# Second-layer linear attention: query projection, gate projections and the first tiles' attention in another order

## The edit

The second query half is projected, and split by ScalarE and VectorE, between the sixth and the seventh tile of keys. The second pair's first gate projection, and the second one of the first pair, are listed ahead of the last `accumulate`; the last gate projection follows it. The high state's products of the first pair, and one of the second pair, are listed ahead of the wait for the low state. The first pair's two tiles lie in two banks (0 and `T1`), and each tile has a signal of its own; the second pair's tiles share one wait.

```diff
+        def attended_tile(t):
+            return ps[:, (0, T1)[t], 0:D] if t < PT else tiles_of(2)[:, t - PT, :]
...
-                dst = tiles_of((0, 2)[pair])[:, t, m * P:(m + 1) * P]
+                dst = attended_tile(pair * PT + t)[:, m * P:(m + 1) * P]
...
-            def attend_hi(pair):
-                for t in range(PT):
-                    attend(pair, t, 0, ql, stateh, start=t == 0)
-                    attend(pair, t, 0, qh, stateh)
-                if pair == 0:
-                    pe.wait_ge(S["c_qhi"], 2)
-                for t in range(PT):
-                    attend(pair, t, 1, qh, stateh)
-
-            def attend_lo(pair):
-                for t in range(PT):
-                    for m in range(KC):
-                        attend(pair, t, m, qh, statel)
-
-            def attend_last(pair):
-
-                for t in range(PT):
-                    last = attend(pair, t, 1, ql, stateh, stop=t == PT - 1)
+            def attend_hi(pair, t, m):
+                attend(pair, t, m, ql, stateh, start=m == 0 and (pair == 0 or t == 0))
+                attend(pair, t, m, qh, stateh)
+
+            def attend_lo(pair, t):
+                for m in range(KC):
+                    last = attend(pair, t, m, qh, statel, stop=m == KC - 1)
                 last.then_inc(S["c_o"], 1)
...
             accumulate(4)
+            q_projection(1)
             pe.wait_ge(S["f_lo"], FCC + 4)
             kv(6)
             accumulate(5)
             kv(7)
             accumulate(6)
-            q_projection(1)
-            accumulate(7)
             u_projection(0, 1)
-            pe.wait_ge(S["c_qlo"], 1)
-            pe.wait_ge(S["c_sthi"], 1)
-            attend_hi(0)
-            pe.wait_ge(S["c_stlo"], 1)
-            attend_lo(0)
-            pe.wait_ge(S["c_qlo"], 2)
-            attend_last(0)
-            attend_hi(1)
-            attend_lo(1)
-            pe.wait_ge(S["c_qlo"], 3)
-            attend_last(1)
             pe.wait_ge(S["u_added"], UB + 4)
             u_projection(1, 0)
+            accumulate(7)
             u_projection(1, 1)
+            pe.wait_ge(S["c_qlo"], 2)
+            pe.wait_ge(S["c_sthi"], 1)
+            for t in range(PT):
+                for m in range(KC):
+                    attend_hi(0, t, m)
+            attend_hi(1, 0, 0)
+            pe.wait_ge(S["c_stlo"], 1)
+            attend_lo(0, 0)
+            attend_lo(0, 1)
+            attend_hi(1, 0, 1)
+            attend_lo(1, 0)
+            for m in range(KC):
+                attend_hi(1, 1, m)
+            attend_lo(1, 1)
             output_turn(0)
             output_turn(1)
...
             kv_hi(5)
+            q_hi(1)
             kv_hi(6)
             kv_hi(7)
-            q_hi(1)
             u_gate(0)
...
             def attended(pair):
-                act.wait_ge(S["c_o"], pair + 1)
                 for t in (pair * PT, pair * PT + 1):
-                    act.activation(sq[:, t, :], tiles_of((0, 2)[pair])[:, t % PT, :], ACT.Square).then_inc(S["c_sq"], 1)
+                    act.wait_ge(S["c_o"], t + 1 if pair == 0 else GT)
+                    act.activation(sq[:, t, :], attended_tile(t), ACT.Square).then_inc(S["c_sq"], 1)
                 for t in (pair * PT, pair * PT + 1):
-                    act.activation(obuf[:, t, :], tiles_of((0, 2)[pair])[:, t % PT, :], ACT.Copy) \
+                    act.activation(obuf[:, t, :], attended_tile(t), ACT.Copy) \
                         .then_inc(S["c_ocopied"], 1)
...
-            def q_lo(m, w=slice(0, GW)):
+            def q_lo(m):
...
             kv_lo(5)
+            q_lo(1)
             kv_lo(6)
             kv_lo(7)
...
             dve.tensor_tensor(statel[:], stateb[:], both, ALU.mult).then_inc(S["c_stlo"], 1)
-            q_lo(1, slice(0, PW))
-            q_lo(1, slice(PW, GW))
```

More of the change, by code:

```diff
@@ L1406, in kv_lo @@
                                   ALU.subtract).then_inc(S["c_kvlo"], 1)
-            def q_lo(m, w=slice(0, GW)):
+            def q_lo(m):
                 dve.wait_ge(S["c_qhi"], m + 1)
-                dve.scalar_tensor_tensor(ql[:, m, w], ps[:, (0, T0)[m], w], 0.0, qh[:, m, w].bitcast(F32),
+                dve.scalar_tensor_tensor(ql[:, m, :], ps[:, (0, T0)[m], :], 0.0, qh[:, m, :].bitcast(F32),
                                          ALU.max, ALU.subtract).then_inc(S["c_qlo"], 1)
```

## The program it belongs to

```python
q = (x @ Wq)...; k = (x @ Wk)...; v = (x @ Wv)...; u = (x @ Wu)...
q = relu(q) / SCALE
k = relu(k) / SCALE
u = silu(u)
kv = jnp.einsum('bhlk,bhlv->bhkv', k, v)      # the state, over all 1,024 tokens
out = jnp.einsum('bhlk,bhkv->bhlv', q, kv)
out = srms_norm(out) * u                      # norm over the 16 channels of a head
return out.reshape(B, L, D) @ Wo
x = x + layernorm(...)                        # then the experts' layer
```

## Baseline

| what | us |
|---|---|
| device time, median of 3 runs (lowest, highest) | 250.66 (249.94, 250.69) |
| profiled execution: span of its slowest core, core 4 | 248.6 |
| spans of the 8 cores | 247.5 to 248.6 |
| TensorE busy in the span | 236.4 (95%) |
| VectorE busy | 168.9 (68%) |
| ScalarE busy | 121.9 (49%) |
| GpSimd busy | 99.9 (40%) |
| stretch 192 to 198 us of the span: TensorE, VectorE, ScalarE busy | 5.20, 4.59, 4.65 |

### Its profile

The page is one execution under the profiler, slowest core; times in us unless marked ns, Lnnn a source line. Parts: engine busy times, 40 slices in busy tenths (PEclk is TensorE's granted clock), DMA queues, the critical chain, the costliest instruction groups (busy, mean ns, idle before and its releaser), DMA issues.

```text
span 248.6 us, 4232 instructions; the slowest of 8 cores (247.5 to 248.6 us)
## 1 busy us (share of the span) xinstructions
PE 236.4 (95%) x1501; PEld 209.9 (84%) x1501; DVE 168.9 (68%) x414; ACT 121.9 (49%) x229; POOL 99.9 (40%) x147
## 2 busy tenths in 40 slices
PE   8699989999999999999999999999999889999993
PEld 6589978888888888888888888889888747999992
DVE  3597877998989873417784343338984786657955
ACT  2783655566565532423532335454343754558423
POOL 2766688778877920003290000900310232710003
PEclk9999999999999999999999999999999999999998
DMA  6962103242321007000000049920000000000002
GB/s 139 224 198 68 41 27 99 92 129 78 109 86 48 0 0 211 2 0 0 3 0 0 3 134 204 126 12 1 0 3 0 0 0 5 0 3 0 0 3 84
DMA packets 11093, 13.25 MB, mean 53 GB/s; under 512 B 3360, under 2 KB 9792, under 8 KB 10944
## 3 DMA queue, kind: packets, MB, share of 16 engines
q1 hardware_dynamic: 11072, 12.98, 21.7%
HBM read 12.45 MB, written 0.52 MB: 52 GB/s over the span
## 4 chain that ended last, share of the span: by engine, by line
PE 79%; DVE 10%; ACT 4%; issue 2%; POOL 2%; DMA 2%; DVEq 0%; POOLq 0%
PE ps L440 25%; PE ps L442 24%; PE ps L441 24%; DMA x<-x_in 2%; PE ps L456 1%; DVE code L1206 1%; PE ps L659 1%; DVE spare L1274 1%; ACT qT L920 1%; PE ps L705 1%; ACT xh L877 1%; DVE field L1210 1%; DVE code L1217 1%; DVE xl L1162 1%; POOL grstd L1750 1%
## 5 line engine op out<-in xcount | busy, mean ns | idle before, releaser
L440 PE MATMUL ps<-xl,wfh 128*128 128x512 f32 (+1 forms) x136 | 52.8, 388 | 1.0 <-DVE xl L1162 0.9
L442 PE MATMUL ps<-xh,wfl 128*128 128x512 f32 (+1 forms) x136 | 51.8, 381 | 0.0
L441 PE MATMUL ps<-xh,wfh 128*128 128x512 f32 (+1 forms) x136 | 51.6, 379 | 0.0
L982 ACT ACTIVATE hh<-ps 128x512 fp32r<-128x512 f32 x32 | 19.2, 599 | 42.4 <-DVE ps L1352 42.4
L442 PE MATMUL ps<-wfh,hl 128*128 128x256 f32 x128 | 36.2, 283 | 0.0
L440 PE MATMUL ps<-wfl,hh 128*128 128x256 f32 x128 | 36.1, 282 | 0.0
L441 PE MATMUL ps<-wfh,hh 128*128 128x256 f32 x128 | 36.1, 282 | 0.0
L1352 DVE TENSOR_TENSOR ps<-hid,ps 128x512 f32<-128x512 f32 x32 | 22.0, 687 | 20.7 <-PE ps L442 12.3
L1715 POOL TENSOR_TENSOR weight<-code,sc 128x384 f32<-128x384 fp8e4 x32 | 31.1, 992 | 3.1 <-DVE code L1217 3.1
L1356 DVE TENSOR_TENSOR hl<-ps,hh 128x512 fp32r<-128x512 f32 x32 | 22.0, 689 | 14.5 <-ACT hh L982 14.5
L440 PEld LDWEIGHTS ps<-xl,wfh 128*128 128x128 f32 x136 | 25.7, 189 | 5.7 <-DVE xl L1162 1.3
(11 more groups left out here) (259 smaller groups left out, 564.6 us busy)
## 6 DMA issues: line engine op xcount, KB each, us to landing
pk<-packed SPq DMA_DIRECT2D x16, 192.0 KB, 2.5
sc<-scales SPq DMA_DIRECT2D x16, 192.0 KB
w1raw<-w SPq DMA_DIRECT2D x1, 1408.0 KB, 8.7
x<-x_in SPq DMA_DIRECT2D x4, 256.0 KB, 4.4
wcraw<-wl SPq DMA_DIRECT2D x1, 1024.0 KB, 6.4
waraw<-wqkv SPq DMA_DIRECT2D x3, 256.0 KB, 5.2
w2raw<-w SPq DMA_DIRECT2D x4, 128.0 KB, 8.1
out<-x SPq DMA_DIRECT2D x4, 128.0 KB, 1.8
```

Source lines behind the costliest of these rows:

```text
L440: pe.matmul(dst, ah, bl, start=start and k == 0, stop=False, skip_group_check=not group_check)
L441: pe.matmul(dst, ah, bh, start=False, stop=False, skip_group_check=not group_check)
L442: last = pe.matmul(dst, al, bh, start=False, stop=stop and k == n - 1, skip_group_check=not group_check)
L982: act.activation(hh[n % SLOTS][:], ps[:, par * 2 + 1, :], ACT.Copy).then_inc(S["hid_hi"], 1)
```

## On the chip

The kernel now needs 0.96% more time.

| | before | after |
|---|---|---|
| device time, median of 13 runs each | 250.69 us | 252.77 us |
| ratio to before (95% interval) | | 1.0096 (1.0075 to 1.0117) |
| profiled execution: device time, span of its slowest core | span 248.6 | 253.87, span 252.1 |
| TensorE busy | 236.4 | 239.9 |
| mean granted clock of the eight cores | 0.995 to 1.000 | 0.977 to 0.993 |

The kernel became slower by 1.0%, or 2.4 us by the ratio (2.1 us by the medians). Two of the 13 runs of the changed kernel, at 268.4 and 268.5 us, were in a slower state with two cores of one die at a clock of 0.87 to 0.88, and the ratios in this document leave such runs out.

The account below looks back on a forecast made before the run. The prediction took a dependence chain, not TensorE's load, to bound the end up to the first gated tile's turn. State 1.4 us later, minus 0.48 us saved, made 0.9 us: 251.6 us likeliest, range 250.7 to 252.5.

Parts of the forecast that it names:

- the stage is set by dependences and not by TensorE's load: From last accumulation to turning of the first gated tile: a dependence chain sets the end; TensorE still waits 0.54 us.
- the state comes 1.4 us later, by twelve gate products of 0.12 us put ahead of it,: Ahead of the last accumulation: two gate projections, twelve products of 0.12 us, start the state about 1.4 us later.
- the second query projection only changes places: Ahead of the last accumulation: the query projection and its halving only move; only the gate projections are new there.
- two products instead of six ahead of the first square save 0.48 us: Between low state and first square: two products where six took 0.90 us, four times 0.12, or 0.48 us less.
- nothing behind the turn changes: After the first gated tile's turn: nothing gives the 0.9 us back; no further loss was counted there.
- TensorE would wait some 2 us at the turn instead of 0.54: At the turn: TensorE gets through its list early and waits some 2 us instead of 0.54; no cost added.
- more of the same chain: Behind the turn: the same dependences go on, then dense TensorE work that can start only after them.
- The prediction's own case for no loss: Attention to turn: tile signals and early low query halves save 1.5 us, giving 250.5 us; within 0.3%: 32%, faster: 8%.

## Looking back

### Why the prediction was wrong: half of the loss was the clock

The prediction was 251.6 us, in a range of 250.7 to 252.5; measured were 252.77 us, 1.0096 of before (1.0075 to 1.0117). The cause has two parts. First, VectorE can start on the attention's state 1.42 us later, since two gate projections stand ahead of it, and since the query projection that used to fill the wait for the last keys' low halves was moved ahead of those keys; 0.45 us of this is won back. Second, TensorE then waits 2.02 us with nothing to do, where it waited 0.54. In that wait, or up to 1.6 us behind it, its granted clock falls to half on every core, which makes the stage from the turn of the first gated tile to the experts' first product 0.83 to 1.42 us longer. Together that is 1.8 to 2.4 us.

**That the stage is set by dependences and not by TensorE's load** was right. The stretch from VectorE's first operation on the state to the turn of the first gated tile, its transpose on TensorE, took 6.10 us before and 5.65 after, the same within 0.02 us on all cores of either kernel, and TensorE waited at its end both times.

**That the state comes 1.4 us later, by twelve gate products of 0.12 us put ahead of it,** was right in size (1.42 us measured), and in part by luck, as the account was half of it. The prediction said that the second query projection only changes places. It does not: it had filled the time that ScalarE and VectorE need to split the last keys and values. Moved ahead of these, it delays them, and leaves a wait of 1.13 us behind them. With that move alone the kernel took 251.61 us, 1.0049 of before, and the state came 1.35 us later; with the changed kernel's gate projections all put back it still came 1.34 us later, at 251.72 us. The gate projections lie in the wait that the query projection had left, and outlast it a little. Without that move, in the kernel before, they too delay the state by 1.42 us, as the wait was then full. So the state has two limits in the changed kernel, the order of TensorE's work and the readiness of the last low halves. Measured from the first keys' product they lie at 20.80 and 20.73 us, 0.07 us apart. The gate projections are the later one, but undoing one part alone gives next to nothing: the sum came out right for a reason that was only one of the two.

**That two products instead of six ahead of the first square save 0.48 us** was right: the turn comes 0.45 us sooner after the state.

**That nothing behind the turn changes** is the step that failed. The prediction saw that TensorE would wait some 2 us at the turn instead of 0.54, measured 2.02, and gave it no price; it took the stage from the turn to the experts' first product as "more of the same chain", and so left it at the 8.65 us of before. It took 9.48 to 10.07 us, since the granted clock was 0.50 for 3.4 or 6.8 us. Three dummy products in the wait brought the stage back to 8.64 to 8.66 us and the kernel to 251.7 us, 1.0042 of before. That is within 0.1 us of the predicted value; by the stages it is 0.97 us above before. The other way round, the kernel before with eleven of the twelve gate products ahead of the turn left out lost the clock on all eight cores and took 251.65 us, 1.0047, with nothing moved up to the turn.

The half clock costs time although VectorE and ScalarE set most of this stage, because the output product lies in it. At the full clock (kernel before, core 4, timeline) the first product starts at 199.63, and VectorE's statistics of the first and the second tile at 200.62 and 201.43:

```profile
199.63 0.36 PE L440 MATMUL ps<-wol,oh 128*128 128x256 f32 x1 [0.26 <-DVE ol L1483]
...
200.62 0.43 DVE L1488 BATCH_NORM_STATS2 ustats<-ps 128x6 f32<-128x256 f32 x1 [0.24 <-PE ps L442]
...
201.43 0.37 DVE L1488 BATCH_NORM_STATS2 ustats<-ps 128x6 f32<-128x256 f32 x1
```

At half clock (changed kernel, core 5, timeline) the same steps are at 201.98, 203.64 and 204.92:

```profile
201.98 0.55 PE L444 MATMUL ps<-wol,oh 128*128 128x256 f32 x1
...
203.19 0.41 PE L446 MATMUL ps<-woh,ol 128*128 128x256 f32 x1
203.40 0.41 PE L444 MATMUL ps<-wol,oh 128*128 128x256 f32 x1
...
203.61 0.41 PE L445 MATMUL ps<-woh,oh 128*128 128x256 f32 x1
...
203.64 0.43 DVE L1483 BATCH_NORM_STATS2 ustats<-ps 128x6 f32<-128x256 f32 x1 [0.81 <-PE ps L446]
...
204.92 0.43 DVE L1483 BATCH_NORM_STATS2 ustats<-ps 128x6 f32<-128x256 f32 x1 [0.38 <-PE ps L446]
```

The second statistics start 2.94 us after the first product instead of 1.80, and the product itself starts 1.72 us after the turn instead of 1.47: 1.14 + 0.25 = 1.39 us, of the 1.41 us by which this stage is longer than in the trace of before. A product of 256 columns follows the last one after 0.21 us (203.40 to 203.61), where it was 0.12. The Trainium skill, "TensorE: Matmul & The Clock Gate", section "Wait — 56ns, not 53.3ns?", gives the columns divided by 1.2 GHz as the distance of two starts at the lower clock. For 256 columns that is an estimate of 0.213 us, and this trace agrees.

The prediction's own case for no loss, that separate signals and the early low query halves let ScalarE and VectorE close up by 1.5 us, did not come about: these stages shortened by 0.45 us.

What stays open is when a shorter wait costs the clock. In the changed kernel with one gate projection instead of two ahead of the state, and another one put behind the attention, the wait at the turn was 1.25 us, and the clock fell on one core of eight in the profiled execution. With only the gate projections moved, in the kernel before, it fell on four: on two of them 1.6 and 1.9 us after a wait of 1.26 and 1.25 us had ended, on the other two ahead of the turn. On the remaining four the wait was as long and the clock held.

### What to carry to other kernels

Work that looks movable may be filling a latency: before moving it ahead, find what the engine would wait for in its place, and count the later of the two limits, order of work and readiness of the data. When a reordering empties TensorE for long, as here from 0.54 to 2.02 us, price the stage behind it at half clock as a case of its own, by the products in it that someone waits for. A part of a change that is undone without effect is not thereby innocent: here either of two moves alone delayed the state by 1.35 to 1.42 us, and both by 1.42.

### What the runs showed of the hardware

The granted clock fell to 0.50 on all eight cores with a wait of 1.84 to 1.85 us at this place, and with one of 2.01 to 2.02; on none with 0.54 to 0.90 us in the profiled executions of four kernels. In between, at 1.24 to 1.26 us, it differed by core and by kernel. On two cores of one of them it fell before the wait at the turn, 2.1 and 1.6 us after waits of 0.61 and 0.43 us for the state's halves, so the longest wait alone doesn't tell whether it falls. Nor did it always fall within a wait: on four cores of the changed kernel it fell 0.2 to 1.6 us after the wait had ended, while TensorE was busy again, and on four cores of the kernel with eleven gate products left out 0.8 to 1.6 us after it. Where it fell, the stage cost 0.8 to 1.4 us more, by how much of it lay at half. Two cores of the changed kernel show the range. On core 5, whose turn is at 200.26, it was at 0.50 until after 206, and the stage took 10.07 us. On core 6, whose turn is at 197.94, it had fallen just before the turn and was back at 1.00 from 201 on, and the stage took 9.48 us.
